# The last two attention heads regrouped by row tile, and the experts' first rows started inside their tail

## What was changed

Heads 14 and 15 share one key and value group. Before, item 14 was head 14 with both row tiles, and item 15 was head 15. After it, item 14 is the first row tile of both heads and item 15 the second row tile of both. The projection of item 14 completes row tile 0, whose residual, statistics, normalisation and transposes are placed between the steps of item 15. For these two items, VectorE takes the context part of the copies and of the smoothing from ScalarE, and the context output has a PSUM bank of its own. The steps of the tail are written out instead of running through the pipeline. The context values and the scale products move behind the first and second expert unit, row tile 1's transposes behind the third, the three filler rounds are dropped, and two of the up projections' low parts go from VectorE to GpSimd.

```diff
@@ attention, scalar
+        exponential(PAIR + 1, 0)
+        pair_probabilities_out(PAIR)
+        exponential(PAIR + 1, 1)
+        over_smooth(PAIR - 1)
+        pair_over_smooth(PAIR)
+        pair_probabilities_out(PAIR + 1)
+        pair_over_smooth(PAIR + 1)
@@ attention, vector
+        def pair_cross_out(i):
+            dve.wait_ge(pT_done, i + 1)
+            dve.wait_ge(pv_done, i - 1)
+            nc.vector.tensor_copy(pxT[:, i % 2], ps_pxT).then_inc(pxT_ready, 1)
+
+        def pair_cross_over_smooth(i):
+
+            dve.wait_ge(pv_done, i + 1)
+            dve.wait_ge(cat_ready, i - 1)
+            for j in range(TT):
+                rows, c = slice(j * 128, (j + 1) * 128), NH + PAIR + j
+                last = nc.vector.tensor_scalar(y[:, i % 2, S + j * 128:S + (j + 1) * 128], ps_o[i][1][:, rows],
+                                               inv_smooth[:, c:c + 1], None, ALU.mult)
+            last.then_inc(y_cross_ready, 1)
...
         def result(t):
-            dve.wait_ge(out_done, NH)
+            dve.wait_ge(out_done, PAIR + t + 1)
...
-        return result
+        tops(PAIR + 1)
+        pair_cross_out(PAIR)
+        output_rounded(PAIR - 2)
+        probability(PAIR + 1, 0)
+        pair_cross_over_smooth(PAIR)
+        probability(PAIR + 1, 1)
+        output_rounded(PAIR - 1)
+        output_rounded(PAIR)
+        beside(PAIR)
+        pair_cross_out(PAIR + 1)
+        beside(PAIR + 1)
@@ attention, tensor
+                h, tile = (s, t) if i < PAIR else (t, s)
+                rows = slice(h * S + tile * 128, h * S + (tile + 1) * 128)
...
+        def pair_projected(i):
+            t = i - PAIR
+            pe.wait_ge(cat_ready, i + 1)
+            wait(pe, x1_ready, t)
+            for part in range(2):
+                for j in range(TT):
+                    last = nc.tensor.matmul(ps_out[:, t, :], cat[:, i % CAT_SLOTS, part, j * 128:(j + 1) * 128],
+                                            w_out[:, part * NH + PAIR + j, :], start=False,
+                                            stop=part + j == TT, skip_group_check=True)
             last.then_inc(out_done, 1)
...
+        scores(PAIR + 1)
+        probabilities_transposed(PAIR)
+        values_weighted(PAIR - 1)
+        values_weighted(PAIR)
+        for i in range(PAIR - PROJECTED_LATER, PAIR - 1):
+            projected(i)
+        probabilities_transposed(PAIR + 1)
+        projected(PAIR - 1)
+        pair_projected(PAIR)
+        values_weighted(PAIR + 1)
+        beside(NH + 1)
@@ the layers after, gpsimd
+            for e in ORDER[DVE_UP_LOWS:]:
+                nc.gpsimd.tensor_tensor(up_low[e], up[:, e], up_high[e].bitcast(F32), ALU.subtract
+                                        ).then_inc(last_up_low_ready, 1)
@@ the layers after, scalar
         def layers():
+            rows_out(0)
+            weights_out(0)
+            router_exponentials(0)
+            weights_out(1)
             keys_out()
-            rows_out(0)
-            router_exponentials(0)
@@ the layers after, vector
-            for t in range(TT):
-                first_layers_result(t)
-                experts_statistics(t)
-            for t in range(TT):
-                normalised(0, t, x1, z, m_rstd_ready, z_ready)
+            first_layers_result(0)
+            experts_statistics(0)
+            second_pair_scaled()
+            normalised(0, 0, x1, z, m_rstd_ready, z_ready)
+            second_pair_rounded()
             rows_low(0)
+            first_layers_result(1)
+            experts_statistics(1)
             router_scores(0)
             best_experts(0)
+            normalised(0, 1, x1, z, m_rstd_ready, z_ready)
@@ the layers after, tensor
-        def layers():
-
-            context_products()
-            keep_warm(HT_BANK, 3)
-            scales_along_rows()
+        def layers(second_pair_projected):
+
             pe.wait_ge(moe_in, MOE_IN)
             rows_transposed(0)
+            second_pair_projected()
+            context_keys()
             logits(0)
             for u in range(UNITS + 1):
                 if u < UNITS:
                     expert_up(u)
                 if u == 0:
+                    context_values()
+                if u == 1:
+                    scales_along_rows()
+                if u == 2:
                     rows_transposed(1)
-                if u == 1:
+                if u == 3:
                     logits(1)
```

## The program it belongs to

```python
# layer 0, attention: 16 heads, each with its own softmax over 256 keys and over a short context
core = gqa(q, k, v); xout = gqa(qx, kx, vx)
cat = concatenate([core, xout])
catq = fp8(clip(cat / proj_smooth))
x = x + einsum('bsi,oi->bso', catq, wproj) * (proj_in_scale * proj_w_scale)
# layer 0, experts: top 2 of 8, and a shared one
xf = layernorm(x)
scores = sigmoid(xf @ gate_w.T); sel = top_k(scores + expert_bias, 2)
for e in range(8):
    h = silu(rin @ w1[e].T) * (rin @ w3[e].T);  out += mask_e * (h @ w2[e].T)
x = x + out + silu(xf @ sw1.T) * (xf @ sw3.T) @ sw2.T
# layer 1: attention with int8 rounding, then an adapter chosen by row
```

## Baseline

| what | value |
|---|---|
| time, median of 3 runs | 178.69 us (178.5 to 178.74) |
| the profiled execution's own time | 179.14 us |
| its span on the slowest core | 177.4 us (176.4 to 177.4 on the eight) |
| TensorE matmul busy | 159.7 us, 90% |
| VectorE busy | 139.8 us, 79% |
| ScalarE busy | 109.8 us, 62% |
| GpSimd busy | 53.6 us, 30% |
| chain that ended last, by engine | PE 51%, DVE 21%, ACT 13%, DMA 7% |

### Its profile

The page is one execution under the profiler, slowest core; times in us unless marked ns, Lnnn a source line. Parts: engine busy times, 40 slices in busy tenths (PEclk is TensorE's granted clock), DMA queues, the critical chain, the costliest instruction groups (busy, mean ns, idle before and its releaser), DMA issues.

```text
span 177.4 us, 3521 instructions; the slowest of 8 cores (176.4 to 177.4 us)
## 1 busy us (share of the span) xinstructions
PE 159.7 (90%) x1096; PEld 140.0 (79%) x1096; DVE 139.8 (79%) x526; ACT 109.8 (62%) x334; POOL 53.6 (30%) x87
## 2 busy tenths in 40 slices
PE   4987969999999999999999998989999999898770
PEld 4966548579999999989988886989899977597660
DVE  1997887966988879999999898577997769578461
ACT  3293494679898976788896978544555654531410
POOL 7903435273852450805335000020041102000500
PEclk9999999999999999999999999999999999999999
DMA  4989999999996999600000000000000000000001
GB/s 92 205 240 364 325 326 208 163 163 274 320 134 210 334 312 288 232 4 0 2 0 4 0 0 2 4 0 2 0 4 0 0 0 4 0 0 4 0 2 61
DMA packets 6343, 18.99 MB, mean 107 GB/s; under 512 B 1772, under 2 KB 3380, under 8 KB 5812
## 3 DMA queue, kind: packets, MB, share of 16 engines
q0 software_dynamic: 2016, 10.75, 24.0%
q1 hardware_dynamic: 4308, 8.01, 16.1%
HBM read 20.59 MB, written 0.26 MB: 118 GB/s over the span
## 4 chain that ended last, share of the span: by engine, by line
PE 51%; DVE 21%; ACT 13%; DMA 7%; issue 4%; POOL 1%; DVEq 0%; ACTq 0%; POOLq 0%
PE ps L1776 7%; PE ps L733 7%; DMA w_q<-in_w_q 7%; PE ps L1791 5%; ACT a_p L370 4%; PE ps L830 3%; PE ps L857 3%; ACT a_px L372 3%; DVE a_top L627 2%; DVE a_q_stats L523 2%; PE ps L816 2%; PE ps L1827 2%; PE ps L763 2%; DVE work L619 2%; PE ps L844 2%
## 5 line engine op out<-in xcount | busy, mean ns | idle before, releaser
L231 POOL TENSOR_TENSOR a_q_rstd<-a_q_var,minus_half 128x8 f32<-128x8 f32 x8 | 13.3, 1660 | 34.4 <-DVE a_q_var L527 34.4
L370 ACT ACTIVATE a_p<-ps,a_top 128x256 f32<-128x256 f32 x32 | 15.4, 482 | 12.2 <-DVE a_top L628 12.0
L830 PE MATMUL ps<-work 128*128 128x256 f32 x64 | 20.0, 395 | 1.1 <-DVE a_kxT L576 1.1
L1168 POOL TENSOR_TENSOR late_rstd<-late_mv,minus_half 128x1 f32<-128x1 f32 x6 | 3.5, 588 | 52.4 <-DVE late_mv L1429 52.4
L58 PE MATMUL ps<-ident 128*128 128x128 f32 x120 | 16.8, 296 | 2.6 <-POOL ident L256 2.6
L733 PE MATMUL ps<-w_q,xs_parts 128*128 128x256 f32 x128 | 17.5, 289 | 1.3 <-DMA w_q<-in_w_q 1.2
L58 PEld LDWEIGHTS ps<-ident 128*128 128x128 f32 x120 | 16.1, 212 | 3.1 <-POOL ident L256 2.6
L857 PE MATMUL ps<-a_pT,work 128*128 128x256 f32 x64 | 17.4, 394 | 1.1 <-ACT a_pxT L379 1.1
L733 PEld LDWEIGHTS ps<-w_q,xs_parts 128*128 128x128 f32 x128 | 15.9, 190 | 2.6 <-DMA w_q<-in_w_q 1.7
L1776 PE MATMUL ps<-w_q,xs_parts 128*128 128x256 f32 x100 | 17.0, 295 | 0.3 <-issue 0.3
L627 DVE TENSOR_REDUCE a_top<-ps 128x1 f32<-128x256 f32 x32 | 13.4, 419 | 3.9 <-PE ps L831 3.2
(11 more groups left out here) (240 smaller groups left out, 409.5 us busy)
## 6 DMA issues: line engine op xcount, KB each, us to landing
w_q<-in_w_q POOLq DMA_DIRECT2D x8, 512.0 KB, 14.9
late_up<-in_up SPq DMA_DIRECT2D x1, 2304.0 KB, 15.3
w_q<-in_up POOLq DMA_DIRECT2D x1, 2304.0 KB, 11.9
a_w_kv<-in_w_kv POOLq DMA_DIRECT2D x4, 512.0 KB, 13.0
a_w_kvx<-in_w_kvx SPq DMA_DIRECT2D x4, 512.0 KB, 9.6
a_w_out<-in_w_out POOLq DMA_DIRECT2D x1, 2048.0 KB, 19.6
late_down<-in_down SPq DMA_DIRECT2D x1, 1152.0 KB, 18.0
late_w_kv<-in_a_wkv SPq DMA_DIRECT2D x1, 512.0 KB, 8.9
```

What stands on the lines that cost most here:

```text
L231: nc.gpsimd.tensor_tensor(out, var, minus_half[0:rows, 0:columns], ALU.pow).then_inc(ready, 1)
L370: nc.scalar.activation(p[:, s, t], ps_s[:, t, 0:S], ACT.Exp, bias=top[:, s, t, 0:1], accum_out=total[:, s, t, 0:1])
L830: nc.tensor.matmul(ps_s[:, t, 0:S], qT[:, g % 2, 0, rows], kT[:, g, :], start=True, stop=True)
```

## Timing with the edit

Change in run time: +1.3%.

The changed kernel took 181.01 us (median of 4 runs, 180.03 to 181.57) against 178.62 us for the kernel before: ratio 1.0127, 95% interval 1.0104 to 1.0151. It is 2.4 us slower; 177.7 us had been forecast. The profiled execution took 181.57 us; its spans by core are 178.3, 179.8, 177.9, 178.1, 177.9, 177.8, 179.1 and 177.7 us, where the eight cores of before lay between 176.4 and 177.4. Two things are thus to be explained: all cores end about 0.9 us later, and two of them, 1 and 6, end another 1.8 and 1.1 us after the median of the eight (178.0 us). Of the kernels further down, two executions are left out of the medians: one of 199.59 us, in which the four cores of one die ended some 20 us after the others at a granted clock of 0.82 to 0.84, and one of 181.23 us, in which a single core ended 3.1 us late.

The account below looks back on a forecast made before the run. TensorE was taken to set the time, with its arithmetic unchanged. Winning 2.0 us of idle and filler, less 0.7 and 0.3 us of new waits, gave 1.0 us won and 177.7 us expected, range 176.9 to 178.6 us.

Parts of the forecast that it names:

- the two parts on GpSimd: Two expert low parts moved to GpSimd, wanted only from the seventh unit on; counted as nothing.
- The regrouping itself: End of attention to start of experts: 2.0 us of idle and filler won, minus 0.7 and 0.3, gives 1.0 us.
- 2.0 us of waits and filler: On TensorE: 0.89 us before last head's transposes, 0.47 before first router product, 0.67 of filler transposes; together 2.0 us won.
- the 0.89 us ahead of the last transposes: TensorE's wait for the previous head's copy; 0.89 us, to be filled by weighting of two items and two projections.
- The wait for normalised rows: From projection's end to normalised rows: 2.9 us, covered by 2.2 us of other work; about 0.7 us stays open.
- the second pair's rounding: VectorE, working in order, rounds the second pair after normalising the rows, before its projection; estimated cost 0.3 us.
- The rival named beforehand: VectorE's row before the first hidden unit: 1 us more waiting, new waits doubled, about 179.5 us; chance of slower 0.11.

Follow-up runs that it names:

- two filler kernels: Changed kernel plus filler transposes in TensorE's three waits: 2, 3 and 7 products (181.17 us, ratio 1.0104), or 1, 1 and 3 (180.20 us, ratio 1.0067).

## Review

### Why the prediction was wrong

**The main cause.** The change gave two subtractions of the up weights (the low parts, 512 columns each) to GpSimd, which does them in 1.29 and 1.28 us just as VectorE takes the router and the normalisation of row tile 1. A cast went from 0.17 to 0.88 us and the normalisation from 0.41 to 1.46, 1.76 us together, and TensorE waited for their results. With GpSimd's two operations cut to one column and nothing else altered, both were back at 0.17 and 0.41 us and the kernel took 178.58 us, 0.36% less than the kernel before took on the same chip; the changed kernel takes 1.27% more than the kernel before. With both parts done by VectorE in gaps where it waited anyhow, the kernel took 178.62 us.

**The step that failed.** The prediction said that the two parts on GpSimd are wanted only from the seventh unit on, "and I count nothing for them". Who needs their result was right; what they do to VectorE while they run was not asked. This term was worth 1.54 us on TensorE's path instead of 0: so much longer was it from the first unit to row tile 1's router product (6.56 us against 5.02 with the parts left out).

**The same mechanism a second time.** GpSimd's key blocks, which the diff doesn't touch, ran after the router in the kernel before. With row tile 1's router moved two units back they fell on two of its operations, and those took 0.97 us each instead of 0.23 and 0.17. The hidden unit behind them came late and TensorE lost 0.42 us. With the key blocks begun after the tenth unit (and the low parts in the gaps) the kernel took 178.22 us, 0.53% under the kernel before, and 0.40 us under the one with early key blocks.

**The clock.** The prediction had no term for it. In the profiled execution the granted clock fell from 1.00 to 0.50 on two of eight cores behind the waits between 121.4 and 124.1 us, which cost the slowest core 1.6 to 1.7 us. As the slowest core sets the time, it needs only one. That the waits bring it on is likely and not shown. For it: with filler matmuls of their size in those waits the kernel took 180.20 us where the changed kernel took 180.92 on the same chip, and over two filler kernels no core was 1.1 us late in eight executions, against five of eight without filler; and four of the eight late cores had a mean clock of 0.980 or 0.981 over their span, where no core that was in time is under 0.989. Against it: the kernel before has a stretch just as idle (1.18 of 2 us busy) and kept its clock, and a second trace of the changed kernel has the same waits at a clock of 1.00. By the Trainium skill, page "TensorE: Matmul & The Clock Gate", section "Part 1: The HAM clock gate (the "warmup" mystery)", the throttled state is the default and activity releases it. The one fall in the traces agrees with that (1.00, then 0.65 and 0.50 behind a stretch that was busy for 1.18 of 2 us). Why cores and kernels with like waits differ stays open.

**What was right, and what came out by luck.** The regrouping itself was to win 1.0 us, and the first expert unit started 2.94 us earlier with 1.81 us of work moved behind it, which is 1.1 us. But the terms did not come out one by one. The prediction counted 2.0 us of waits and filler as won. Of the 0.89 us ahead of the last transposes 0.24 stayed, and 0.28 us came new ahead of the last weighting; on the other side 0.34 us ahead of the first unit went that had not been counted. The wait for normalised rows, forecast as 0.7 us, was 0.52; the second pair's rounding, forecast as 0.3, left its projection's weight load waiting for 0.27. So the total of this part fits in part because its errors cancel. With both GpSimd effects taken out the kernel was 0.94 us faster than before (178.22 against 179.16 us), though that kernel also starts its key blocks later than the kernel before does.

**The accounts.** Won 1.1, lost 1.54 to the low parts and 0.42 to the key blocks: 0.9 us later, and the median span of the eight cores went from 177.05 to 178.0 us. Executions with a late core took 1.1 us more (mean of five 181.3 us, of three without 180.2); how much of that is the clock is known for one execution only. Together this makes 2.0 of the measured 2.4 us; about 0.4 us is not accounted for.

**The rival named beforehand** had VectorE's long row of work before the first hidden unit starve TensorE, at 179.5 us. Its place was right and its cause was not: with VectorE's order unchanged and GpSimd's two operations cut to one column, no wait was left there.

### What to carry to other kernels

Before work goes to GpSimd because nobody needs it soon, look at what VectorE does while it runs: here a subtraction or product of 512 columns, 1.0 to 1.3 us long, held up a cast, a normalisation and products of two SBUF tensors beside it until it ended, while operations that read PSUM and the index search went on. It is not so for every GpSimd operation, so look at the rows (the last section has a case). Put such work where VectorE waits or reads PSUM, or give it to VectorE in one of its gaps. And where TensorE is the bound and its clock full, look at every core's clock behind a new cluster of short waits: in one execution here it fell on two of eight cores, and the slowest core sets the time.

### What the runs showed of the hardware

- A VectorE cast of two columns, begun 0.43 us after a GpSimd subtraction of 1.29 us, ended with it (120.26 and 120.24 us); the normalisation started next and ended 0.16 us after the second subtraction (121.64 and 121.48). So VectorE looks stopped, not slowed in proportion. The Trainium skill, page "SBUF — State Buffer", section "Who interferes with whom", says that VectorE and GpSimd share one pair of ports, that the later of the two "**fully blocks**", and that a VectorE instruction with two SBUF inputs, or a cast or tensor_scalar in a mode that uses both ports, is such a case. The trace agrees beside GpSimd's operations of 512 columns: 0.17 to 0.88 us for the cast, 0.23 to 0.97 us for the product of two SBUF tensors, 0.16 us kept by the index search, 0.29 us kept by the hidden unit with its input in PSUM.
- Beside a small GpSimd operation of greater length it was otherwise. In the changed kernel (core 1) the power of 128x8 values takes GpSimd 1.65 us, and VectorE's normalisations of 256 columns, from SBUF to SBUF, keep their 0.35 us in the middle of it. Why these two are not held up no run here shows.

```profile
50.13 1.65 POOL L234 TENSOR_TENSOR a_q_rstd<-a_q_var,minus_half 128x8 f32<-128x8 f32 x1 [2.20 <-DVE a_q_var L552]
...
50.86 0.35 DVE L661 TENSOR_SCALAR a_p<-a_p,a_total 128x256 f32<-128x256 f32 x1
```

- The kernel before had the stop too, unseen: a copy of 16 columns took 1.00 us beside the key blocks and ended with them (131.18 and 131.14 us), and TensorE had no wait behind it.
- TensorE's clock fell on two cores of the changed kernel's first trace behind three waits, none longer than 0.74 us, with matmuls between them. In eight executions of the changed kernel eight of 64 cores ended at least 1.1 us behind the median of their execution; with the waits filled, none of 64; in the kernel before, 4 of 232.
